# Local attention: the mask is added by VectorE, in place, together with the row maxima

**Profile.** How to read it: one execution, slowest core, us unless ns; L and a number is a source line. 1 busy time by engine, 2 the same in 40 slices (tenths; PEclk the granted TensorE clock), 3 DMA queues, 4 the chain that set the end, 5 groups by cost and what they waited for, 6 DMA issues and landing times. The chain is left out here.

```text
span 4497.3 us, 63642 instructions
## 1 busy us (share of the span) xinstructions
PE 3757.8 (84%) x18288; PEld 2304.9 (51%) x18352; DVE 2317.6 (52%) x5230; ACT 1773.7 (39%) x4026; POOL 1622.8 (36%) x1753
## 2 busy tenths in 40 slices
PE   6999999999589996997899969949999999549940
PEld 4666666666345554553555535524555554336630
DVE  3666665666355652223655523326566565245556
ACT  2544444454245553111555531115555554114420
POOL 2333333333366663002566612332222222252234
PEclk8999999999799998998999989969999999659975
DMA  6555665556201111343001122122222221249952
GB/s 94 70 76 68 83 82 77 71 66 85 65 15 47 47 42 54 147 170 136 29 34 39 40 64 65 60 72 54 63 53 53 53 58 30 70 159 312 314 176 73
DMA packets 246895, 378.58 MB, mean 84 GB/s; under 512 B 56366, under 2 KB 183410, under 8 KB 240242
## 3 DMA queue, kind: packets, MB, share of 16 engines
q1 hardware_dynamic: 233202, 355.52, 33.6%
q0 software_dynamic: 6144, 16.79, 1.1%
q10 hardware_dynamic: 7296, 3.22, 0.3%
HBM read 170.43 MB, written 84.93 MB: 57 GB/s over the span
## 5 line engine op out<-in xcount | busy, mean ns | idle before, releaser
L766 DVE TENSOR_REDUCE a_neg_max<-a_ps 128x1 f32<-128x384 f32 (+3 forms) x768 | 438.2, 595 | 283.8 <-PE a_ps L508 254.0
L2549 DVE TENSOR_REDUCE c_neg_max<-c_ps 128x1 f32<-128x512 f32 x512 | 340.9, 684 | 241.8 <-PE c_ps L2195 240.1
L2388 ACT ACTIVATE c_probsT<-c_ps 128x512 f32<-128x512 f32 x512 | 299.1, 598 | 390.4 <-PE c_ps L2207 381.8
L367 POOL TENSOR_SCALAR_AFFINE_SELECT a_probs_c<-a_probs_c 128x256 f32<-128x256 f32 (+1 forms) x384 | 185.9, 494 | 716.3 <-ACT a_probs_c L654 716.2
L654 ACT ACTIVATE a_probs_c<-a_ps 128x512 f32<-128x512 f32 x640 | 355.3, 600 | 126.7 <-PE a_ps L524 102.3
L1123 PE MATMUL w_ps_e<-w_wqkv,w_hT 128*128 128x512 f32 x768 | 369.3, 606 | 16.3 <-DVE w_crossed L1378 8.3
L1061 POOL TENSOR_TENSOR w_probs<-w_probs,w_inv 128x1024 f32<-128x1024 f32 x128 | 242.3, 1893 | 368.9 <-DVE w_inv L1419 368.9
L505 PE MATMUL a_ps<-a_packed_qk 65*128 65x128 f32 (+3 forms) x1024 | 331.2, 366 | 28.2 <-DVE a_neg_max L766 14.7
L542 PE MATMUL a_ps<-a_probs_c,a_v 128*64 128x512 f32 (+3 forms) x2048 | 318.1, 454 | 0.8 <-POOL a_probs_c L367 0.8
L524 PE MATMUL a_ps<-a_packed_qk 67*128 67x512 f32 (+3 forms) x1024 | 294.6, 350 | 0.7 <-DMA a_packed_qk<-a_max_half 0.7
L2195 PE MATMUL c_ps<-c_packed_qk 68*128 68x512 f32 x512 | 260.8, 514 | 4.9 <-DVE c_neg_max L2549 2.5
(11 more groups left out here) (321 smaller groups left out, 7755.3 us busy)
## 6 DMA issues: line engine op xcount, KB each, us to landing
a_packed_qk<-a_halves SPq DMA_DIRECT2D x512, 128.0 KB, 4.6
d_w<-in_L_ffn_second SPq DMA_DIRECT2D x71, 516.0 KB, 5.1
d_w<-in_L_ffn_first SPq DMA_DIRECT2D x71, 512.0 KB, 5.1
rows_dram<-f_zeros SPq DMA_DIRECT2D x8, 4096.0 KB, 15.8
c_packed_qk<-c_halves SPq DMA_DIRECT2D x256, 128.0 KB, 2.3
w_v<-w_v_next SPq DMA_DIRECT2D x16, 1024.0 KB, 4.5
d_rows<-rows_dram SPq DMA_DIRECT2D x71, 128.0 KB, 4.3
mixed_dram<-d_y SPq DMA_DIRECT2D x71, 128.0 KB
```

The source lines that it names most:

```text
L766: nc.vector.tensor_reduce(neg_max[:, hd // 2 % 2, hd % 2, maps[0]:maps[-1] + 1, i], bank("s", (hd, k))[:, 0:len(maps) * keys].rearrange("p ...
L2388: nc.scalar.activation(probsT[:, q % 2, r, :], ps_again[u % 2][:, :], ACT.Exp).then_inc(exp_done.sem, 1)
L2549: nc.vector.tensor_reduce(neg_max[:, g % 2, 0, s % GS:s % GS + 1], bank("s", s)[:, :], AX.X, ALU.max, negate=True).then_inc(max_ready.sem, 1)
```

**Starting point.**

| What | Value |
| --- | --- |
| time, median of 3 runs | 4495.08 us (4494.84 to 4502.6) |
| profiled execution: time, span | 4499.35 us, 4497.3 us |
| TensorE busy over the span | 3757.8 us (84%) |
| VectorE busy | 2317.6 us (52%) |
| ScalarE busy | 1773.7 us (39%) |
| GpSimd busy | 1622.8 us (36%) |
| first local attention layer, about 1273 to 1780 us: busy of 507 us | TensorE 455.76, VectorE 267.39, ScalarE 266.68, GpSimd 295.96 |
| GpSimd's multiply of the probabilities (L1061), mean | 1893 ns, 128 times |
| ScalarE's exponential (L1312), mean | 478 ns, 512 times |

**Task.**

```python
def local_attention(q, k, v):                 # q, k: l2norm, scales, rotary
    bq = q.reshape(b, h, w, 128, d) * 8.0
    bk, bv = look_around(bk), look_around(bv) # each window sees itself and the one before
    sim = einsum('bhwid,bhwjd->bhwij', bq, bk)
    mask = (i < j) | (i > j + 128) | (j == -1)
    sim = where(mask, -finfo.max, sim)
    attn = softmax(sim, axis=-1)
    return einsum('bhwij,bhwjd->bhwid', attn, bv)
```

**Modification.** The mask becomes fp32 and no longer goes through TensorE: the two identity products per step are gone, and every score product opens and closes its own accumulation. VectorE adds the mask to each of the four tiles in PSUM and keeps its row maximum with one combined instruction per tile, then negates the four maxima in a fifth. In even steps the first tile has no window before it, so its first 128 columns are neither touched by VectorE nor exponentiated; their place in the buffer of probabilities is cleared once at the start. `standing_wait` is a wait followed by a semaphore increment that nobody waits for.

```diff
-        ident, ident_h = sb("ident", [P, P]), sb("ident_h", [P, P], bf16)
-        mask = sb("mask", [P, 3, W], bf16)
+        ident = sb("ident", [P, P])
+        mask = sb("mask", [P, 3, W])
...
-        neg_max = sb("neg_max", [P, SETS, 4])
+        neg_max, maxima_of = sb("neg_max", [P, SETS, 4]), sb("maxima", [P, SETS, 4])
...
-        passed = signal("passed", 0)
+        passed, passed_dve, max_found = signal("passed", 0), signal("passed_dve", 0), signal("max_found", 4 * STEPS)
...
+            for n in range(0, SETS, 2):
+                nc.gpsimd.memset(probs[:, n, :, 0, 0:P], 0.0).then_inc(made_pool.sem, 1)
+                pool.wait_ge(made_pool.sem, n // 2 + 2)
...
                 out = ps_s[s % 2]
-                for r in range(2):
-                    nc.tensor.matmul(out[:, r, :], ident_h[:, :], mask[:, half:half + 2, :], start=True, stop=False)
                 for i in range(2):
...
                                                 qkT[rows, 0, j, t * P:(t + 1) * P], qkT[rows, 1, j, keys],
-                                                start=False, stop=i == 1)
+                                                start=True, stop=True)
...
                     for i in range(2):
-                        at = 2 * r + i
-                        last = nc.scalar.activation(probs[:, s % SETS, r, i, :], ps_s[s % 2][:, r, i * W:(i + 1) * W],
+                        at, lo = 2 * r + i, P if s % 2 == 0 and i == 0 else 0
+                        last = nc.scalar.activation(probs[:, s % SETS, r, i, lo:W], ps_s[s % 2][:, r, i * W + lo:(i + 1) * W],
                                                     ACT.Exp, bias=neg_max[:, s % SETS, at:at + 1],
                                                     accum_out=sums[:, s % SETS, at:at + 1])
...
             def maxima(b, s):
-                dve.wait_ge(scores_ready.sem, scores_ready.at(b, s + 1))
-                nc.vector.tensor_reduce(neg_max[:, s % SETS, :], ps_s[s % 2][:, :, :].rearrange("p r (t n) -> p (r t) n", n=W),
-                                        AX.X, ALU.max, negate=True).then_inc(max_ready.sem, 1)
+
+                for r in range(2):
+                    for i in range(2):
+                        at, lo = 2 * r + i, P if s % 2 == 0 and i == 0 else 0
+                        tile = ps_s[s % 2][:, r, i * W + lo:(i + 1) * W]
+                        standing_wait(dve, scores_ready.sem, scores_ready.at(b, s + 1), passed_dve.sem)
+                        nc.vector.tensor_tensor_reduce(tile, tile, mask[:, s % 2 + i, lo:W], 1.0, -3e38, ALU.add, ALU.max,
+                                                       accum_out=maxima_of[:, s % SETS, at:at + 1]).then_inc(max_found.sem, 1)
+                dve.wait_ge(max_found.sem, max_found.at(b, 4 * (s + 1)))
+                nc.vector.tensor_scalar(neg_max[:, s % SETS, :], maxima_of[:, s % SETS, :], -1.0, None, ALU.mult)\
+                  .then_inc(max_ready.sem, 1)
...
-    con["window_mask"] = np.stack([first, rest, rest], 1).astype(bf)
+    con["window_mask"] = np.stack([first, rest, rest], 1).astype(np.float32)
```

More of the change, by code:

```diff
@@ L997, in _ @@
                                   vec[other:other + 32].partition_broadcast(P)))
-            loads.append((ident_h[:, :], con["ident_h"]))
             loads.append((mask[:, :, :], con["window_mask"]))
@@ L3241, in mask_constants @@
     q, k = np.arange(128)[:, None], np.arange(128)[None, :]
-    con = {"ident": np.eye(128, dtype=np.float32), "ident_h": np.eye(128, dtype=bf)}
+    con = {"ident": np.eye(128, dtype=np.float32)}
     con["causal_wide"] = np.where(k > q, low, 0.0).astype(np.float32)
```

**Predicted.** TensorE was taken to set the pace in the local attention. Per batch +0.4 + 1.0 - 1.8 = -0.4 us, times 16 about -6 us, with +10 us for dearer passes: 4500 us, 4460 to 4550 in 8 of 10 cases.

**Outcome.** The kernel now needs 0.8% more time.

| | Before | After |
| --- | --- | --- |
| time, median of 4 runs | 4498.84 us (4494.84 to 4505.84) | 4537.17 us (4529.27 to 4538.6) |
| ratio | | 1.008, 95% interval 1.0061 to 1.0099 |
| profiled execution: time, span | 4499.35, 4497.3 us | 4535.98, 4534.2 us |
| TensorE busy over the span | 3757.8 us | 3735.8 us |
| VectorE busy over the span | 2317.6 us | 2379.7 us |

The kernel became 38 us slower, 0.8%. TensorE was relieved as planned, and is idle instead. Over the whole span its busy time fell by 22 us only, at a mean granted clock of 0.909 beside 0.916. This is the stretch that answers to the earlier trace rows, with the same columns: 174.45 us of TensorE instead of 186.10, 122.51 us of VectorE instead of 115.59.

The account below looks back on a forecast made before the run.

Parts of the forecast that it names:

- the way it ends: Whole kernel: the sign of the change, slower given 0.45, faster 0.33, within 0.2% 0.22.
- One reading: Local attention, steps with two rotations: VectorE already runs without a gap there.
- the other scores keep their gain, about 1.8 us: Local attention, scores outside the two waits for GpSimd: TensorE's relief is kept, about 1.8 us per batch.
- the passes: VectorE, each step: four passes, a wait and a negation replace one reduction, about 0.75 us more a step.
- The lean to dearer passes: VectorE: passes carry an extra result and a semaphore step, so +0.2 us, +10 us on the time.
- how the delays add up: Per batch: +0.4 us at step 1's result and +1.0 us in the last steps, against -1.8 us.
- the reciprocal of step 1: VectorE, behind the maxima of step 2: about 1.6 us later, that third of the batch about 0.4 us longer.
- 1.0 us for step 5: Last steps, GpSimd's chain behind step 5's maxima: TensorE already waits 0.77 us, another 1.0 us is added.
- 0.7 us of slack: Between GpSimd's multiply for step 1 and TensorE's transposition of its result: 0.7 us to spare.
- GpSimd's waits: TensorE waits for GpSimd at step 1's result, about 0.4 us longer, and in the last steps, another 1.0 us.
- the prediction's own rate: Whole kernel: every 0.1 us by which the passes are estimated too cheap gives 5 us back.

**Why the prediction was only half right.**

**The main cause.** Four combined passes and a negation keep VectorE 0.61 us (odd steps) or 0.35 us (even steps) longer than one reduction, and in steps 1, 2 and 5 (of the eight in a batch) all of that lengthens the batch, by 1.57 us. With the new form in those three steps alone the kernel took 1.0047 of the time before, with it in the other five steps alone 1.0 (0.9991 to 1.001). TensorE's relief is worth next to nothing to set against it: with the mask products simply left out of the old kernel the time was 4497.83 beside 4500.43 us.

**Right: the way it ends.** The prediction leaned to slower and named the links: the reciprocal of the step before stands behind the maxima, GpSimd's multiply waits for it, and TensorE waits for GpSimd in the last steps. Moving that reciprocal ahead of the maxima in steps 2 and 5 brought the kernel down to 1.0033 of the time before, from 1.008, and its batches without a drop of TensorE's clock to 62.3 us, beside 62.8 us before. One reading was too simple: VectorE has a gap of 0.34 us between the maxima of steps 1 and 2, but it waits there for ScalarE behind the same maxima.

**Wrong: "the other scores keep their gain, about 1.8 us" a batch.** It is worth 16 x 1.8 = 29 us of the forecast. It credited the saved mask products of steps 3 to 5, and of the others between the two waits, because TensorE was the busiest engine, 186 of 200 us. But GpSimd runs without a gap from its multiply of step 1 to that of step 3, 15.88 to 34.66 us into a batch, and VectorE from there to the maxima of step 5. TensorE's transpositions came only 0.56 us (step 1) and 0.29 us (step 3) behind the end of GpSimd's multiply, and in step 5 they waited for it, so what it saved became waits. Only step 0 kept its 0.5 us. The waits of TensorE for GpSimd and for ScalarE's evacuations grew from 6.4 to 28.3 us in five batches, and putting the products back took 15.3 us of them away and left the mean batch at 64.8 us.

**Wrong in size: the passes.** They were put at 0.75 us a step above the reduction and cost 0.48 us. The accumulator reads hide under the next pass, and passes of 128x256 follow each other every 0.38 us. The lean to dearer passes, + 10 us, went the wrong way.

**Wrong in size: how the delays add up.** The prediction put the reciprocal of step 1 off by 1.6 us and let 0.4 us of that reach the end, and added 1.0 us for step 5. The way from 1.6 to 0.4 us is not given; against its own 0.7 us of slack, 0.9 us would be left. Measured are 0.95 us, all of which GpSimd's gapless run carries on to step 5, and 0.61 us there.

**Missed: ScalarE's way.** TensorE's largest new waits, 1.39 us in step 2 and 1.74 us in step 6, are for a copy of transposed probabilities that ScalarE does only behind the exponentials, which wait for the maxima. The prediction had GpSimd's waits alone. With the reciprocal moved ahead in all steps the waits for GpSimd were gone and the batch was still 64.8 us: the wait for ScalarE ahead of the turns of q and k had grown from 2.1 to 3.1 us, and the turns ran at half the clock, 5.77 us. Two ways lead from the same maxima to TensorE. ScalarE's did not set the length of a batch by itself: with the reciprocal ahead in steps 2 and 5 alone TensorE still waited 1.94 us for it in step 6, and yet its batches without a drop of the clock took 62.3 us, beside 62.8 us before.

**Missed: the clock.** In the turns of q and k, behind a wait of 2.1 us that both kernels have, TensorE's clock fell in six of the ten batches measured before and in nine of ten after. With the mask products put back into the kernel after it fell in four. The windows, in the columns length, busy time by engine, granted clock and DMA, are two successive batches of the kernel before, then one of the kernel after:

```profile
1455.40:1459.60 4.20, 3.60 (x24) 2.65 (x26) 1.52 (x3) 1.76 (x3) 0.00 (x0) 1.00 0.00 0
...
1518.20:1523.10 4.90, 4.73 (x24) 3.60 (x26) 1.42 (x3) 1.75 (x4) 0.00 (x0) 0.65 0.00 0
```

```profile
1520.70:1525.80 5.10, 4.67 (x26) 3.80 (x26) 1.38 (x2) 1.90 (x4) 0.00 (x0) 0.67 0.00 0
```

A mean of 0.65 is a stretch spent mostly at the lower of the two levels, 1.2 GHz. It made the batch of before 63.6 instead of 62.8 us, so three more drops in ten batches are about 0.25 us a batch on average. The Trainium skill, in "TensorE: Matmul & The Clock Gate", What's actually happening, says that the gate follows how busy TensorE has been recently. The trace agrees in that the drops stand behind waits, but the same wait of 2.1 us stands ahead of the first of these rows, at full clock, and with the mask products left out of the old kernel, where TensorE waits more, the clock fell in six batches of ten, no more than before. Why the kernel after has more drops is not shown.

**The sum.** Per batch: + 0.95 + 0.61 for the maxima and - 0.5 for the products of step 0, 1.06 us, which is what the next batch's scores are late by. With 0.25 for the clock it is 1.3 us; measured 64.8 - 63.3 = 1.5 us, so 0.2 us are unassigned. Sixteen batches make 24 of the 38 us.

**How close the forecast was.** The errors work against each other. With passes at their measured price the prediction's own rate, 5 us for each 0.1 us, takes 13 us off its sum, and the lean of 10 us goes as well: about 4480 us. It came as near to 4537 us as 4500 us because the dear passes stood in for relief that never came, and that is luck.

**What stays open.** The two layers of local attention, each from TensorE's first product to its first in the feed-forward behind it, took 1139.7 us before and 1171.3 us after in the profiled executions. That is 31.6 us of the 37 us between the two spans, with the 24 us of the batches among them. The same measure is 1139.6 us with the mask products left out of the old kernel, 1136.4 us with the new form in the five harmless steps, 1160.8 us with it in the other three, and 1167.2 us with the mask products put back into the kernel after.

The rest of the loss has no link in the chain above. Some of it lies at the end of the second layer, from the last transposition that starts a batch to the last sum of its output: 117.3 us before, 126.8 after, of which the two batches in it explain 3 us. Here is its end before (2618 to 2640 us) and after (2640 to 2670 us), in the same columns:

```profile
2618.00:2640.00 22.00, 16.07 (x99) 11.36 (x97) 2.22 (x5) 8.02 (x25) 3.83 (x3) 1.00 0.00 1
```

```profile
2640.00:2670.00 30.00, 23.08 (x97) 15.53 (x97) 2.79 (x13) 8.54 (x26) 3.98 (x3) 0.66 0.00 1
```

About as many products kept TensorE busy for 7 us longer at 0.66 of the clock. The dearer maxima of steps 1, 2 and 5 are not needed for it: the same end took 123.8 us with the mask products left out of the old kernel and 123.5 us with the new form in the five harmless steps, neither of which was slower as a whole. Another 8 us are in a later token attention that the change does not touch: 799.0 us before and 806.8 after, from its first to its last product of probabilities and values, and 799.5 us with the mask products put back.

A lower clock is common to all runs of the kernel after, so it is no accident of one execution: its mean was 0.909 to 0.912 in the four runs, 0.912 to 0.919 in the 35 runs of the old kernel beside the experiments, and 0.917 to 0.920 in the four with the mask products put back. How many of the 14 us outside the batches this accounts for, and why the clock is lower, is not shown.

**What to carry to other kernels.**

Taking work from the busiest engine helps only where that engine's next wait is not already near. Here it was 93% busy and yet came only 0.29 to 0.56 us behind a chain through two other engines, so about 4 us of relief a batch became 0.5 us. Before moving work, look for stretches in which the receiving engine, or one that it releases, runs without a gap: what was added there counted in full here, while the same instructions in five other steps cost nothing that could be measured. And when an instruction is brought forward, ask what it releases early and what that will hold up.

**What the runs showed of the hardware.**

In these traces VectorE's instructions with two SBUF operands were held up until GpSimd's had ended. VectorE's addition of two SBUF operands, 128x512, takes 0.68 us alone, 1.20 us before and 2.06 us after in step 4, each time ending about 0.55 us behind GpSimd's multiply. Here are GpSimd's multiply and VectorE's addition after:

```profile
1497.67 1.89 POOL L1064 TENSOR_TENSOR w_probs<-w_probs,w_inv 128x1024 f32<-128x1024 f32 x1
```

```profile
1498.06 2.06 DVE L1386 TENSOR_TENSOR w_rope<-w_rope,w_crossed 128x512 f32<-128x512 f32 x1
```

It goes the other way too: GpSimd's scaling of a 128x512 tile, 1.04 us as a rule, took 1.47 us when VectorE's addition had begun 0.10 us ahead of it (in step 2 of the kernel after). With the reciprocal moved ahead in all steps even the negation of a 128x4 tile, with one SBUF operand, was stretched from 0.17 to 1.83 us. The Trainium skill, in "SBUF — State Buffer", Who interferes with whom, describes this as an exclusive lock on a port pair, in which the one that comes second is blocked for the other's whole instruction; the rows above agree. The combined passes, which read PSUM and one SBUF operand, kept their 0.47 us beside GpSimd's work in step 7 of that kernel.
